# Sixteen turns of a software pipeline: loop body with register operands, or written out

**Trace summary.** The page is one execution under the profiler, slowest core; times in us unless marked ns, Lnnn a source line. Parts: engine busy times, 40 slices in busy tenths (PEclk is TensorE's granted clock), DMA queues, the critical chain, the costliest instruction groups (busy, mean ns, idle before and its releaser), DMA issues. The chain is left out here.

```text
span 619.1 us, 15635 instructions
## 1 busy us (share of the span) xinstructions
PE 505.0 (82%) x3700; PEld 374.6 (61%) x3700; DVE 478.9 (77%) x1595; ACT 445.5 (72%) x1557; POOL 301.3 (49%) x884
## 2 busy tenths in 40 slices
PE   0563989899898989889897988988897988878882
PEld 0452667676666666676766666666666667665662
DVE  3546788888888787887888888888888878886734
ACT  3334888878687787867788787868778786868661
POOL 0364447375554537365463646556463736544202
PEclk9999999999999899998999999999999899999997
DMA  5111011111111001111111011111110011000000
GB/s 146 34 63 40 6 48 36 52 52 53 52 51 51 33 32 37 51 51 51 51 51 37 14 51 51 51 51 51 51 50 32 20 51 51 17 19 19 18 18 35
DMA packets 15355, 26.69 MB, mean 43 GB/s; under 512 B 2096, under 2 KB 2864, under 8 KB 15328
## 3 DMA queue, kind: packets, MB, share of 16 engines
q1 hardware_dynamic: 10720, 18.00, 8.9%
q10 hardware_dynamic: 4608, 8.39, 4.0%
HBM read 17.99 MB, written 4.19 MB: 36 GB/s over the span
## 5 line engine op out<-in xcount | busy, mean ns | idle before, releaser
L1429 PE MATMUL bank<-si,tb 128*128 128x128 bf16 (+1 forms) x384 | 98.3, 302 | 0.0
L1430 PE MATMUL bank<-sj,tb 128*128 128x128 bf16 (+1 forms) x384 | 97.9, 301 | 0.0
L1442 PE MATMUL bank<-w2c,ht 128*128 128x128 f32 x640 | 94.4, 292 | 0.0
L1442 PEld LDWEIGHTS bank<-w2c,ht 128*128 128x128 f32 x640 | 78.9, 194 | 18.3 <-issue 18.3
L708 ACT ACTIVATE sq<-bank 128x128 f32<-128x128 f32 x320 | 83.9, 282 | 3.5 <-PE bank L1442 2.8
L1106 DVE TENSOR_TENSOR sit<-bank,rstd 128x512 f32<-128x512 bf16 x80 | 55.1, 688 | 24.1 <-PE bank L1416 10.6
L708 ACT ACTIVATION_READ_ACCUMULATOR sq<-bank 128x1 f32 x320 | 68.2, 213 | 0.0
L1453 PE MATMUL bank<-z,sit 128*128 128x128 f32 x512 | 67.6, 275 | 0.0
L1453 PEld LDWEIGHTS bank<-z,sit 128*128 128x128 f32 x512 | 62.3, 192 | 0.0
L350 POOL TENSOR_TENSOR w<-w,adjt 128x512 f32<-128x512 f32 x16 | 21.1, 1316 | 84.4 <-ACT w L618 66.6
L1440 PE MATMUL bank<-b2k,onesb 3*128 3x512 bf16 x80 | 30.6, 382 | 36.4 <-ACT ht L690 35.9
(11 more groups left out here) (215 smaller groups left out, 1370.9 us busy)
## 6 DMA issues: line engine op xcount, KB each, us to landing
xts<-x_t SPq DMA_DIRECT2D x16, 256.0 KB, 2.9
x_all<-x_n SPq DMA_DIRECT2D x16, 256.0 KB, 3.1
adjt<-adj_t SPq DMA_DIRECT2D x16, 256.0 KB, 2.5
adjs<-adj_n SPq DMA_DIRECT2D x16, 256.0 KB, 2.5
x_all<-x1s ACTq DMA_DIRECT2D x16, 256.0 KB, 2.6
out<-fo ACTq DMA_DIRECT2D x16, 256.0 KB, 2.3
ch<-c_fp SPq DMA_DIRECT2D x1, 416.0 KB, 3.7
cf<-c_f SPq DMA_DIRECT2D x1, 192.0 KB, 2.4
```

Of the source, the lines that this page charges most:

```text
L1429: mm(h_ps[:, cols_], tb[:, u, n, 0:128], si[:, s, cols_], start=(n == 0), stop=False)
L1430: last = mm(h_ps[:, cols_], tb[:, u, n, 128:256], sj[:, s, cols_], start=False, stop=(n == PARTS - 1))
L1442: last = mm(y_ps[:, cut(n)], ht[:, cut(n)], w2c[:, :], start=False, stop=(n == CH - 1))
```

**Timings so far.**

- median of three runs: 624.08 us (619.95 to 624.77)
- the profiled execution: 620.93 us, span 619.1 us
- instructions of the profile: 15635
- busy: TensorE / weight load: 505.0 us (82%) / 374.6 us (61%)
- busy: VectorE: 478.9 us (77%)
- busy: ScalarE: 445.5 us (72%)
- busy: GpSimd: 301.3 us (49%)
- mean granted TensorE clock: 0.985
- DMA: 26.69 MB, mean 43 GB/s

**Computes.**

```python
def reference(x, adj, att_w, att_b, W1, b1, W2, b2, gamma, beta):
    # layer 0: hyperbolic attention
    x_t = logmap0(x, C)
    att = sigmoid((x_t @ att_w[:D])[:, :, None] + (x_t @ att_w[D:])[:, None, :] + att_b) * adj
    x_local = logmap(x[:, :, None, :], x[:, None, :, :], C)
    x = _layernorm(x + expmap(x, einsum('bij,bijd->bid', att, x_local), C))
    # layer 1: an MLP on every edge
    hi, hj = x @ W1[:H], x @ W1[H:]
    h = relu(hi[:, :, None, :] + hj[:, None, :, :] + b1)
    y = layernorm(einsum('bijk,kl->bijl', h, W2) + b2) * gamma + beta
    return _layernorm(x + einsum('bij,bijh->bih', adj, y))
```

**Change tried.** The loop of `run_groups` is gone: all turns are written out with integer group numbers, on every engine. Ten calls of `settle`, a wait for VectorE's setup (`ones` at 2) that is met before the first turn's work, are left out of functions called in the turns.

```diff
         def run_groups(eng, body, lags):
-            def turn(t):
+            for t in range(groups + lags):
                 body(*(t - lag if 0 <= t - lag < groups else None for lag in range(lags + 1)))
-
-            for t in range(lags + 1):
-                turn(t)
-            with eng.Fori(1, groups - lags) as g:
-                body(*(g + lags - lag if lag < lags else g for lag in range(lags + 1)))
-            for t in range(groups, groups + lags):
-                turn(t)
...
             def weights_2(g):
-                settle(pool)
                 pool.wait_ge(sem["w0"], g + 1)
...
             def distance(g, k):
                 q = TILES * g + k
                 if not isinstance(q, int):
                     q = act.to_reg(q)
-                settle(act)
                 act.wait_ge(sem["mid"], g + 1)
...
             def mask_ranks(g):
-                settle(dve)
                 dve.wait_ge(sem["adj_loaded"], 16 * g + 16)
```

**Estimate beforehand.** No engine was taken as saturated: VectorE, TensorE and ScalarE hand tiles on in fixed order, so VectorE's lost time lengthens the turn. 9.5 us for eleven turns plus 1.5 allowed, about 11 off 624.1, gave 613 us, between 607 and 620.

**Outcome.**

| | before | after |
|---|---|---|
| median of six runs each | 623.33 us (619.95 to 624.77) | 606.72 us (604.92 to 607.03) |
| the profiled execution, and its span | 620.93, 619.1 us | 605.71, 603.9 us |
| mean granted TensorE clock | 0.985 | 0.993 |

A forecast was written before the change was run, and what follows sets the result against it.

The forecast's parts named there:

- The direction and the mechanism: Looped turns on VectorE and ScalarE: waits and addresses from registers cost time; faster by over 1% given 0.83.
- the clock: TensorE's lowered clock: a turn at 0.95 took 1.24 us more; six more such turns would shrink the gain to some 3.5 us.
- the price of a turn: VectorE's and ScalarE's loop: 0.86 us lost per looped turn, 35.05 against 34.19; over eleven turns 9.5 us.
- the repeated waits: Waits for VectorE's setup, repeated in the turns: long met and mostly behind running work, worth nothing to 0.5 us.
- The allowance for TensorE and GpSimd: Writing out the twelve looped turns of these two engines: 1.5 us gain allowed for both together.
- The slower side: Instruction loading: late blocks costing each of eleven turns 1.9 us would give 634 us; slower given 0.03.

**Why the prediction was wrong.**

**The main cause.** The kernel became 16.6 us faster because VectorE, and after it ScalarE, no longer lose time to waits and addresses that come from registers. In each looped turn VectorE had 53 instructions that only compute with registers, about 0.05 us each and two thirds of them for semaphore waits; written out it has none. With VectorE's turns alone written out the kernel took 609.5 us, with ScalarE's as well 605.3, against 623.0 of the kernel before beside them. That is the whole gain, with TensorE, GpSimd and the DMA-issuing engine still in their loops. By the trace, about 11 x 1.09 = 12.0 us of it are shorter turns (35.07 to 33.98 us), and the rest is mostly turns at a lowered TensorE clock that no longer occur.

**The direction and the mechanism held.** It was said that register operands on VectorE and ScalarE cost time in every loop turn, read from a written-out turn beside a looped one in the kernel before. VectorE's stretch in the middle of the turn, from its copy of the projections to the middle column, took 3.39 us in the loop's first pass and takes 2.39 now, as in that written-out turn. But the 1.00 us that was read there belongs to that first pass only: in all later ones the stretch took 3.16 or 3.17 us, so its price was 0.77. The turn of 35.05 us that was called steady is that first pass, in which VectorE was busy for 30.52 us against 29.4 to 29.5 in the later ones; its length was typical, as the others at full clock took 35.07.

**The size of the gain missed: 11 us were forecast, 16.6 came, and 606.7 us lies 0.3 below the range of 607 to 620.** Two terms of the sum were off.

The first and larger one is the clock. The prediction saw one turn of 36.29 us with the clock at 0.95, and took it as a risk only: denser TensorE work may bring more such turns. The opposite happened. In the profile before, three of eleven loop turns were such turns, 3 x 1.23 = 3.7 us; in the profile after there is none. Why they went is only in part shown. In the loop TensorE waited 0.64 to 0.90 us for ScalarE's second hidden rows, in the written-out kernel mostly 0.51. With a ScalarE copy added to the changed kernel that made this wait 0.93 us, two turns of 1.3 us more at the lowered clock came back and the mean clock went from 0.992 to 0.987. But a loop kernel that read its group-indexed tiles at fixed addresses had the wait of 0.9 us and no such turn. The profiled execution of before was also among its faster ones (620.9 us at a mean clock of 0.985; of fourteen later runs thirteen gave 622.4 to 624.9 us at 0.976 to 0.981, and one 619.0 us at 0.989), so a usual run probably had more such turns than the three seen. The Trainium skill, in "TensorE: Matmul & The Clock Gate", section "A second HAM failure mode: psum-queue depth-cycling", describes a TensorE that idles briefly but often between groups of matmuls and then swings between its two clock levels. The trace agrees on the two levels and on the short waits: in the turn of 36.29 us the wait just before the fall was 0.89 us, and a mean of 0.50 over a microsecond is the lower level, 1.2 GHz. It doesn't show that the short waits are the cause.

The second is the price of a turn: 0.86 us was forecast, 1.09 measured. The written-out turn that was compared, turn 4 at 34.19 us, was a little longer than a written-out turn is later on. With only VectorE and ScalarE written out turn 4 took 34.09 us and most later ones 33.92 to 33.94. Why is open: in the changed kernel turn 4 took 33.98 us like the rest, and there the repeated waits and the loops of TensorE and GpSimd are gone as well. So 11 turns were worth 12.0 us and not 9.5.

**The allowance for TensorE and GpSimd, 1.5 us, was wrong, and by luck it made up part of the 2.5 us that the turn price lacked.** With their loops kept the kernel was no slower than with everything written out (605.3 against 608.0 us, both with the repeated waits in).

**The repeated waits: "nothing to 0.5 us".** With all turns written out and the ten waits kept the kernel took 608.0 us against 606.7, and the intervals of the two ratios overlap. They may be worth about 1 us; it isn't shown.

**The slower side.** It was said that instruction loading could cost late blocks in every turn, and this was given little. Loading went from 0.30 to 0.88 MB, 0.6% of the DMA engines' span, and the turns agree to 0.1 us but one that is 0.3 longer. This agrees with the Trainium skill, "Runtime: NRT & Kernel Launch", section "Instruction fetch mechanics": straight code is streamed in blocks, at a cost that is mostly hidden. The Trainium skill also warns there that a taken branch forces a fetch, and a stall, where its target lies outside the blocks held. On VectorE no stall shows here: the step over the loop's end took 1.03 us with the branch and 1.03 without, the branch being passed while four instructions of the engine ran.

**What stays open.** Reading at fixed addresses inside the loop shortened the turn by 0.33 us of the 1.09 and VectorE's stretch by 0.1 us. That kernel still had 47 of VectorE's 53 register instructions in a turn, five in six of them at semaphore waits. So most of the loss belongs to waits against registers, as far as counting in the trace can say; they weren't run apart, nor was the instruction that computes a register told from the wait or address that uses it. What makes the clock fall is open too: the fixed-address loop had the wait of 0.9 us and kept its clock, on other data in the later groups, and with idle copies added to VectorE the clock fell behind another wait, of 1.04 us, that stands in every turn of the changed kernel as well.

**What to carry to other kernels.**

Where a loop's waits and addresses come from registers, look for a written-out turn of the same kernel and compare it with a looped one; count the instructions that only compute with registers, and ask of each engine whether a delay on it reaches the turn: writing out was worth 13.5 us on VectorE, 4.3 on ScalarE and nothing on the other three, TensorE, the busiest, among them. Compare settled turns, neither the last before the loop nor the loop's first pass. And count the turns at a lowered TensorE clock before calling them chance: in the profiled executions they were 3.7 us, or about a quarter of the gain, and they went with the change instead of growing in number.

**What the runs showed of the hardware.**

In the kernel before, and in the changed kernel with a ScalarE copy added, the granted TensorE clock fell to 0.50 for some 3.4 us after waits of only 0.9 to 1.0 us in an otherwise busy turn (busy for 30 of 34 to 35 us), and cost 1.2 to 1.3 us each time. With 0.5 us in the place of that wait, in the changed kernel, it never fell between filling and draining, though a wait of 1.04 us for the tables stands in each of its turns; and with 0.9 us there and the fixed reads it didn't either: the length of one wait isn't the whole rule. VectorE's 53 register instructions in a looped turn, 0.04 to 0.06 us each, cost the turn 0.83 us together with the waits and addresses that they serve. A VectorE delay of 0.38 us in the middle of a turn lengthened the turn by 0.24 us, though VectorE was idle for 4.4 us of it.
